# Causal attention: masked probabilities zeroed on GpSimd instead of mask products on TensorE, and four sets of probabilities instead of three

## The edit

The two mask products after each diagonal score product are gone (the constant `mask_k` too). The exponentials of the masked places are thus computed from unmasked scores. When the four exponentials of a diagonal step are done, one `affine_select` on GpSimd writes 0 over the places where the key is ahead of the query, in the 128 first columns of each of the four heads, and the value product waits for that. GpSimd's splitting of the maxima is interleaved with these selects in the order of TensorE's program. `DEPTH` goes from 3 to 4. The model that lays the order drops the cost of the mask products, and holds a diagonal step's value product back by 0.85 us. Some lines of the model stand twice after the change.

```diff
-BANKS, UNIT, SLOT, DEPTH = 7, 0, 1, 3
+BANKS, UNIT, SLOT, DEPTH = 7, 0, 1, 4
...
-TURN_LAG, ROWS_LAG, FILLED, FREED = 1.2, 3.5, 0.2, 0.15
+TURN_LAG, ROWS_LAG, FILLED, FREED, KEEP = 1.2, 3.5, 0.2, 0.15, 0.85
...
+        diagonal = [kt >= TPB * CHUNKS[k][0] for k, kt in self.steps]
+        self.diagonal = [sum(diagonal[:s + 1]) * diagonal[s] for s in range(len(diagonal))]
...
-                values_at = max(pe, *rows, slot_end[self.score_slot[at][3]] + FREED)
+                kept = KEEP if self.diagonal[at] else 0.0
+                values_at = max(pe, *rows, slot_end[self.score_slot[at][3]] + FREED + kept)
...
-                pe = stream(score_at, par, 1 - off, kt >= TPB * CHUNKS[k][0])
+                pe = stream(score_at, par, 1 - off, False)
...
                 if copy_from is not None:
                     act = copied = max(act, copy_from) + 0.6
                     copy_from = None
+                act = slot_end[-1]
+                if copy_from is not None:
+                    act = copied = max(act, copy_from) + 0.6
+                    copy_from = None
...
-                               qs[own_with_max(par), pair, q, off:BLK], start=True, stop=not diag)
-                if diag:
-                    mm = hide(dst[:, 0:P], par, mask_k)
+                               qs[own_with_max(par), pair, q, off:BLK], start=True, stop=True)
                 mm.then_inc(s_st[par], 1)
...
-                pe.wait_ge(s_e, plan.score_slot[s][3] + 1)
+                if kt >= TPB * q:
+                    pe.wait_ge(s_kept, plan.diagonal[s])
+                else:
+                    pe.wait_ge(s_e, plan.score_slot[s][3] + 1)
...
-            for k in range(NC):
+            def split_max(k):
...
+            def keep_causal(s):
+
+                k, kt = steps[s]
+                if kt >= TPB * CHUNKS[k][0]:
+                    pool.wait_ge(s_e, plan.score_slot[s][3] + 1)
+                    tile = probs[:, s % DEPTH, :, :, 0:P].rearrange("p a b q -> p (a b) q")
+                    pool.affine_select(tile, tile, [[0, 4], [1, P]], ALU.is_ge, 0.0, base=0, channel_multiplier=-1).then_inc(s_kept, 1)
+
+            for s, (k, kt) in enumerate(steps):
+                for j in range(4):
+                    for n in plan.units_before[s][j]:
+                        for done in plan.values_after_unit.get(n, ()):
+                            keep_causal(done)
+                        if n in plan.turn_after_unit:
+                            split_max(plan.turn_after_unit[n])
+                    for done in plan.values_after_scores.get((s, j), ()):
+                        keep_causal(done)
+                    if (s, j) in plan.turn_after_scores:
+                        split_max(plan.turn_after_scores[s, j])
+            for done in plan.values_left:
+                keep_causal(done)
```

More of the change, by code:

```diff
@@ L105, in lay @@
         item, scored = 0, [0, 0]
+        act, copy_from, copied = 0.0, None, 0.0
         act, copy_from, copied = 0.0, None, 0.0
@@ L150, in lay @@
                 at = len(values_end)
-                values_at = max(pe, *rows, slot_end[self.score_slot[at][3]] + FREED)
+                kept = KEEP if self.diagonal[at] else 0.0
+                values_at = max(pe, *rows, slot_end[self.score_slot[at][3]] + FREED + kept)
+                if steps[at][1] == 0:
+                    values_at = max(values_at, copied + FREED) if copy_from is None else 1e9
                 if steps[at][1] == 0:
@@ L188, in lay @@
                     copy_from = pe + 0.2
+                if at + 1 in self.steps_through:
+                    copy_from = pe + 0.2
                 if self.units_before[s][j]:
@@ L209, in lay @@
                     copy_from = None
+                act = slot_end[-1]
+                if copy_from is not None:
+                    act = copied = max(act, copy_from) + 0.6
+                    copy_from = None
                 free[b] = (slot_end[-1], (SLOT, len(slot_end)))
                 item += 1
+        self.ends = pe, act, max_end[-1]
         self.values_left = range(len(values_end), len(steps))
@@ L257, in first_attention @@
     mask_q = sb("mask_q", [P, 2, P], BF16)
-    mask_k = sb("mask_k", [P, 2, P], BF16)
     sel = sb("select", [P, 2, 3, 2, P], BF16)
@@ L281, in first_attention @@
     s_dve, s_dstat = sem("dve_chain"), sem("stats_done")
-    s_pool, s_rstd = sem("pool_chain"), sem("rstd_done")
+    s_rstd = sem("rstd_steps")
     s_xn, s_xt, s_xtc = sem("xn_done"), sem("xt_turned"), sem("xt_copied")
@@ L320, in _ @@
                 sp.dma_start(dst[:, :], a[name]).then_inc(s_const, 16)
-            for dst, name in ((identb, "identb"), (mask_q, "mask_q"), (mask_k, "mask_k")):
+            for dst, name in ((identb, "identb"), (mask_q, "mask_q")):
                 sp.dma_start(dst[:, :, :], a[name]).then_inc(s_const, 16)
@@ L333, in inverse_deviation @@
                 pool.wait_ge(s_dstat, TPB * (g + 1))
-                pool.tensor_scalar(rstd[:, tiles], mv[:, tiles, 1], 1e-5, None, ALU.add).then_inc(s_pool, 1)
-                pool.wait_ge(s_pool, g + 1)
+                pool.tensor_scalar(rstd[:, tiles], mv[:, tiles, 1], 1e-5, None, ALU.add).then_inc(s_rstd, 1)
+                pool.wait_ge(s_rstd, 2 * g + 1)
                 pool.tensor_tensor(rstd[:, tiles], rstd[:, tiles], half[:, 0:TPB], ALU.pow).then_inc(s_rstd, 1)
@@ L369, in layer_norm @@
             def layer_norm(g):
-                dve.wait_ge(s_rstd, g + 1)
+                dve.wait_ge(s_rstd, 2 * g + 2)
                 for t in range(TPB * g, TPB * (g + 1)):
@@ L539, in first_attention @@
     s_e, s_av, s_oc = sem("exps"), sem("values"), sem("out_copied")
+    s_kept = sem("causal_kept")
     plan = Plan()
@@ L592, in scores @@
                 off = max(0, kt - TPB * q) * P
-                diag = kt >= TPB * q
                 slot = plan.score_slot[s][j]
@@ L623, in turn_max @@
                 mm.then_inc(s_turn, 1)
-            pe.wait_ge(s_const, 16 * 5)
+            pe.wait_ge(s_const, 16 * 4)
             for s, (k, kt) in enumerate(steps):
@@ L1769, in shape_constants @@
     c["mask_q"] = on_each_half(ahead)
-    c["mask_k"] = on_each_half(ahead.T)
     select = np.zeros((P, 2, 3, 2, P), f32)
```

## What the kernel has to compute

```python
def attention(x):                       # x: layer norm of (1, 2048, 128)
    q, k, v = heads(x @ Wq.T), heads(x @ Wk.T), heads(x @ Wv.T)
    q, k = rope(q, k)
    scores = einsum('bqhd,bkhd->bhqk', q, k) / sqrt(8)
    scores = where(triu(ones(S, S), k=1), -inf, scores)
    attn = softmax(scores)
    return einsum('bhqk,bkhd->bqhd', attn, v).reshape(1, S, 128) @ Wo.T

x = x + attention(layernorm(x))
x = x + two_local_layers(layernorm(x))  # windows of 64, 8 heads of 64; gelu feed-forward
```

## The kernel as it stood

| | |
|---|---|
| time, median of 3 (range) | 865.06 us (863.57 to 866.55) |
| the profiled execution, its span | 865.0 us, 863.2 us |
| TensorE, VectorE, ScalarE, GpSimd busy | 791.0, 656.3, 588.5, 328.1 us |
| granted TensorE clock, mean | 0.972 of full speed (2.4 GHz) |
| causal stage | about 70 to 457 us of the span |

### Profiler output for the unedited kernel

One profiled execution on the slowest core, in us unless ns is written; L12 is line 12 of the kernel. 1 busy time (PEld: TensorE's weight loads), 2 busy tenths in 40 slices (PEclk: granted clock), 3 DMA queues, 4 the chain that ended last, 5 costly groups with the idle time before them and its releaser, 6 DMA issues. The chain is left out here.

```text
span 863.2 us, 20149 instructions
## 1 busy us (share of the span) xinstructions
PE 791.0 (92%) x7712; PEld 426.0 (49%) x7712; DVE 656.3 (76%) x1313; ACT 588.5 (68%) x1324; POOL 328.1 (38%) x288
## 2 busy tenths in 40 slices
PE   4767999999999999999999779999999889999998
PEld 2324434443343333233326546666775557666755
DVE  5768889999999999999703676877754677777653
ACT  4662467778786888888895467677763467776742
POOL 4420000000000000000001799999753898899440
PEclk9985979999999999999999999999999999999999
DMA  6000000000000000000004311121230011211101
GB/s 198 1 1 2 2 2 3 2 2 2 2 2 1 1 3 2 1 3 2 2 1 164 106 39 32 33 47 34 47 116 4 13 39 36 45 36 32 43 22 38
DMA packets 26547, 24.96 MB, mean 29 GB/s; under 512 B 12458, under 2 KB 19924, under 8 KB 26196
## 3 DMA queue, kind: packets, MB, share of 16 engines
q1 hardware_dynamic: 26452, 23.67, 10.1%
HBM read 12.13 MB, written 1.05 MB: 15 GB/s over the span
## 5 line engine op out<-in xcount | busy, mean ns | idle before, releaser
L704 DVE TENSOR_REDUCE max_part<-ps 128x1 f32<-128x512 f32 (+3 forms) x640 | 341.9, 602 | 15.9 <-PE ps L581 8.1
L660 ACT ACTIVATE probs<-ps 128x512 f32<-128x512 f32 (+3 forms) x640 | 290.0, 559 | 69.0 <-PE ps L597 34.9
L581 PE MATMUL ps<-k_stack,q_stack 48*128 48x512 bf16 (+3 forms) x640 | 161.2, 364 | 4.3 <-DVE max_part L704 1.9
L597 PE MATMUL ps<-q_stack,k_stack 50*128 50x512 bf16 (+3 forms) x640 | 156.9, 358 | 5.4 <-DMA q_stack<-max_rows 4.7
L612 PE MATMUL ps<-probs,v_rows 128*32 128x512 f32 (+3 forms) x1280 | 153.1, 551 | 2.4 <-ACT early L666 1.2
L687 POOL CAST max_high<-max_neg 128x16 bf16<-128x16 f32 x16 | 3.1, 196 | 356.7 <-DVE max_neg L711 356.7
L1533 POOL TENSOR_TENSOR norms<-norms,minus_half 128x16 f32<-128x16 f32 x32 | 93.7, 2929 | 2.7
L581 PEld LDWEIGHTS ps<-k_stack,q_stack 48*128 48x128 bf16 x640 | 49.2, 96 | 87.0 <-DVE max_part L704 44.8
L597 PEld LDWEIGHTS ps<-q_stack,k_stack 50*128 50x128 bf16 x640 | 45.5, 94 | 85.9 <-ACT probs L660 46.7
L1617 DVE TENSOR_TENSOR early<-ps,xpos_tab 128x512 f32<-128x512 f32 x64 | 41.5, 686 | 54.3 <-PE ps L1164 49.1
L1525 POOL TENSOR_TENSOR early<-early 128x1024 f32<-128x1024 f32 x32 | 75.6, 2362 | 13.6 <-DVE early L1604 13.6
(11 more groups left out here) (126 smaller groups left out, 1299.8 us busy)
## 6 DMA issues: line engine op xcount, KB each, us to landing
v_shifted<-v_l SPq DMA_DIRECT2D x62, 130.0 KB, 2.4
early<-in_rope SPq DMA_DIRECT2D x4, 512.0 KB, 7.8
xpos_tab<-in_xpos SPq DMA_DIRECT2D x2, 1024.0 KB, 6.5
wqkv<-in_wqkv SPq DMA_DIRECT2D x2, 768.0 KB, 7.4
xpos_tab<-in_xpos SPq DMA_DIRECT2D x2, 768.0 KB, 9.5
x_rows<-in_x SPq DMA_DIRECT2D x4, 256.0 KB, 4.7
q_stack<-max_rows SPq DMA_DIRECT2D x64, 2.0 KB
early<-xa SPq DMA_DIRECT2D x32, 32.0 KB
```

Of the source, the lines that this page charges most:

```text
L581: mm = pe.matmul(dst, qs[own(par), pair, t // TPB, t % TPB * P:(t % TPB + 1) * P], ks[own(par), pair, c, 0:keys], start=True, stop=not diag)
L597: mm = pe.matmul(dst, ks[own_with_max(par), pair, kt // TPB, kt % TPB * P:(kt % TPB + 1) * P], qs[own_with_max(par), pair, q, off:BLK], st ...
L660: act.activation(probs[:, s % DEPTH, j // 2, par, 0:BLK - off], ps[:, plan.slot_bank[plan.score_slot[s][j]], 0:BLK - off], ACT.Exp, scale= ...
L704: dve.tensor_reduce(mpart[:, t % 2, 2 * par + pair % 2, c:c + 1], ps[:, plan.unit_bank[n], 0:width(n)], X_AXIS, ALU.max).then_inc(s_smr, 1)
```

## On the chip

The edit cost 1.1% of the run time.

| | before | after |
|---|---|---|
| time, median | 865.8 us | 874.4 us (873.0 to 875.5) |
| ratio | | 1.0108 (1.0085 to 1.0132) |
| profiled execution, span | 863.2 us | 872.8 us |
| VectorE's first reduction to its last row of maxima | 69.55 to 426.86, 357.3 us | 68.23 to 435.68, 367.5 us |
| from there to the end of ScalarE's last copy in the stage | to 461.74, 34.9 us | to 471.06, 35.4 us |

The 865.8 us are the median of four executions of the kernel before, the 865.06 us above that of three. In both kernels the causal stage is taken here up to the end of its last copy, 461.7 us in the kernel before, not to about 457.

The account below looks back on a forecast made before the run. The prediction took VectorE to bound the causal stage up to about 427 us, then ScalarE alone. Its terms, 3.8 + 2 - 1 = 4.8 us won, took 865.1 to 860.3 us, range 853 to 867.

Parts of the forecast that it names:

- What bounds the stage: Causal stage, 70 to 457 us: VectorE bounds it up to about 427 us, then ScalarE alone; VectorE's idle time is winnable.
- 3.8 us from the early slices: Slices 80 to 100 and 110 to 140 us: half of VectorE's 7.5 us idle time won back, 3.8 us.
- 2 us at the end: End of the causal stage: about half of some 11 exponentials of chunk 14 go ahead, winning 2 us.
- 1 us for the last select: Last step of the causal stage: its select on GpSimd lies bare on the path, costing about 1 us.
- The way to a slower kernel: Causal stage: TensorE with less to do shows gaps, three more clock falls and no gain, about 873 us; slower 0.17.

## Afterwards

### Why the prediction was wrong

The prediction was 860.3 us, range 853 to 867, with 0.60 on faster; 874.4 us was measured.

**The main cause.** The slowdown comes from the new order in which TensorE's products are laid, not from the work that was moved. `Plan.lay`, a model with fixed durations, lays that order, and the change altered the model together with the kernel. With the new work (selects on GpSimd, no mask products for the exponentials, four sets of probabilities) in the order of before, the kernel took 866.9 us, 1.0019 of before (0.9992 to 1.0047). With the work of before in the new order and four sets it took 880.4 us, 1.0192 (1.0141 to 1.0242).

How the order does it is read from profiles. In the new order the score products run ahead and the maxima products fall behind. When 16 score products of the chunk before are left, 8 maxima products of chunk 7 are outstanding instead of 1, and 19 of chunk 10 instead of 8; this count is called the backlog here. TensorE then has next to no score products to mix in and works at VectorE's pace, and its clock falls: 59.4 us at 1.2 GHz between 70 and 420 us, 30.5 before. VectorE's idle time before its reductions went from 15.9 to 25.7 us, and 8.6 us of the increase lie in 5 us slices with a fallen clock. From 190 to 205 us, at a clock of 0.66, VectorE was busy 11.2 us; with filler products that kept the clock at 1.00 there, 14.3 us.

**What bounds the stage: right.** The prediction said that VectorE bounds it up to the last row of maxima, that the change neither gives VectorE work nor takes any from it, and that what counts is its idle time. It did the same 342 us of reductions, and its idle time before them grew by 9.8 us, nearly all of the 10.1 us by which its part of the stage grew. But the prediction let this idle time only shrink in its sum.

**3.8 us from the early slices: the failing step.** VectorE idled 7.5 us in the slices 80 to 100 and 110 to 140 us, where TensorE is the slower one. The prediction took half of that as won, and had no term for the order being laid anew by the same edit: it put that at nothing without a reason. With the new work, the new order made VectorE's part of the stage 12.5 us longer than the old order did (367.5 against 355.0 us). Nor was the gain there. In the changed kernel VectorE was busy 0.7 us less in these two slices than before. With the new work in the old order it was busy 1.0 us more, 17.8 and 25.6 us instead of 17.2 and 25.3, of which a part can be the stage's start, which came 0.9 us earlier. So about a quarter of the 3.8 us, at most, was to be had. From 110 to 120 us the clock is low in every kernel of this study (0.50 to 0.70), after 10 us in which TensorE was busy 6.2 to 6.9 us; fewer mask products don't fill these.

**2 us at the end: wrong.** The prediction let about half of some 11 exponentials of chunk 14 go ahead of the last row of maxima. They did not. Between the copy of the last rows of maxima and the copy of chunk 14's output ScalarE has 31 exponentials before, 31 after (the 23 and 8 below) and 31 in the old order with the new work. The kernel after:

```profile
438.38 0.57 ACT L663 ACTIVATE max_rows<-ps 8x512 bf16<-8x512 f32 x1
438.86 8.52 ACT L673 ACTIVATE probs<-ps 128x512 f32<-128x512 f32 x23
447.65 4.03 ACT L673 ACTIVATE probs<-ps 128x512 f32<-128x512 f32 x8 [0.28 <-PE ps L609]
451.49 0.68 ACT L679 ACTIVATE early<-ps 128x512 f32<-128x512 f32 x1
```

From the last row of maxima to the last copy of the stage it took 34.9 us before and 35.4 after, and 37.3 us in the old order with the new work. ScalarE's idle time before its exponentials was 69.0 us before, 70.6 after and 68.3 us in the old order: TensorE's freed time hardly reached it. The 2.3 us by which VectorE's part was shorter in the old order with the new work were given back at the end.

**1 us for the last select: nearly right.** It was sized from an addition of 1.26 us on GpSimd. The select takes 0.635 us in the mean, and the last copy of the stage waits 1.25 us for TensorE instead of 0.55, so 0.7 us lie bare. Before, then after:

```profile
461.14 0.60 ACT L666 ACTIVATE early<-ps 128x512 f32<-128x512 f32 x1 [0.55 <-PE ps L612]
...
470.46 0.60 ACT L679 ACTIVATE early<-ps 128x512 f32<-128x512 f32 x1 [1.25 <-PE ps L625]
```

The select is the reason: the wait is 0.55 us in the two kernels without selects and 1.25 us in all six with them.

**The way to a slower kernel: right in its sign, wrong in its cause.** The prediction named three further falls of the clock at 2.8 us each, with 873 us, and gave slower 0.17. Falls came: near 190 us VectorE idled 3.8 us of 15 (before: none), from 262 to 285 us 3.6 us (before 1.3), from 350 to 360 us 1.6 us (before 0.2). That 873 lies so near 874.4 us is in part luck, for the prediction put the falls down to TensorE having less to do. In the old order, with just as little to do, the time at 1.2 GHz is 32.8 us, about that of before. With more to do, the work of before in the new order, it is 43.9 us. It is how the products are spread, not how many there are.

By the Trainium skill, "TensorE: Matmul & The Clock Gate", section "What's actually happening", the default state is throttled and activity releases it. The traces agree as far as they go: from 180 to 190 us, before the clock fell, TensorE's busy time was 8.69 us after and 9.57 before, and with the filler products it was 10.00 us and the clock stayed. That page also says there that the number of cold matmuls at a kernel's start varies from run to run of one kernel. Here it is the mean clock of the whole execution that varies: the new work in the old order took 862.4 to 872.0 us, with mean clocks of 0.970 to 0.957.

**What stays open.** Which property of the new order does it is only partly known. The table has what each kernel did; idle time (before VectorE's reductions) and time at 1.2 GHz (70 to 420 us) are of one profile each. The ratios go by the kernel before in the same series (863.3 to 865.8 us).

| kernel | time, ratio to before | backlog at chunks 7, 10 | at 1.2 GHz | VectorE idle |
|---|---|---|---|---|
| before | 865.8 us | 1, 8 | 30.5 us | 15.9 us |
| new work, old order | 866.9 us, 1.0019 | 1, 8 | 32.8 us | 14.5 us |
| old work, new order | 880.4 us, 1.0192 | 8, 19 | 43.9 us | 26.0 us |
| after: new work, new order | 874.4 us, 1.0108 | 8, 19 | 59.4 us | 25.7 us |
| after, with 78 filler matmuls at the borders of chunks 7 and 10 | 873.1 us, 1.0100 | 8, 19 | 43.5 us | 23.3 us |
| after, with score products held back at these borders | 878.3 us, 1.0173 | 8, 20 | 60.6 us | 25.4 us |
| after, with the mask products' cost left in the model | 869.8 us, 1.0073 | 3, 17 | 35.9 us | 18.5 us |
| after, with maxima products preferred up to chunk 10 | 871.8 us, 1.0110 | 2, 11 | 34.0 us | 17.9 us |

Neither the backlog nor the fallen clock foretells the time alone. The filler products took 16 us from the time at 1.2 GHz and gave VectorE 2.4 us. The work of before in the new order has less time at 1.2 GHz than the changed kernel and is the slowest: 15.2 us of VectorE's idle time lie there in slices at full clock. The last kernel has a small backlog, and took 868 us in two executions and 875 us in two. That the falls carry the loss of the changed kernel is read from slices of single profiles and from executions whose time goes with their clock; a kernel with the new order and no fall at all was not made.

Two edits of the model bring the backlog about. One drops the mask products' cost. The other is a line that stands twice and takes back the 0.6 us that ScalarE's copies cost. Laid without the chip, an order with the cost kept and the line once has a backlog of 0 and 8, with four sets of probabilities. It is the first kernel to try next, and no run has its time.

### What to carry to other kernels

When an edit also changes the numbers of a model that lays an engine's order, it is two changes: measure the new work in the old order and the old work in the new order before you judge either. Compare the two laid orders before any run, and read each changed line of the model for what it does to the model's state: a line that stands twice is not always idle. Where TensorE works at the pace of another engine, look at the granted clock in slices ahead of its share of busy time. A freed engine is worth only what the engine that ends the stage gets of it: read that one's idle time first.

### What was not expected

- One number in a planning model (0.11 us per diagonal product), with no instruction changed in kind or count, took the ratio to the kernel before from 1.0108 to 1.0073; the two intervals just overlap.
- More work on TensorE made a stretch faster: with 78 filler matmuls at two borders, VectorE was busy 14.3 us from 190 to 205 us instead of 11.2. The kernel as a whole gained nothing to speak of, and the clock fell near 250 and 315 us instead.
- Executions of one and the same kernel fell into groups by clock: with maxima products preferred, 868.1 and 868.5 us at 0.970 and 0.965, 875.1 and 875.6 us at 0.958 and 0.961.
- The 64 selects on GpSimd, 40.3 us in all, did not slow VectorE's reductions: 602 ns in the mean before, 604 after.
